# Attention with a mixture of experts: the value products of two head groups share one PSUM bank

**Profiler page.** One profiled execution on the slowest core, in us unless ns is written; L12 is line 12 of the kernel. 1 busy time (PEld: TensorE's weight loads), 2 busy tenths in 40 slices (PEclk: granted clock), 3 DMA queues, 4 the chain that ended last, 5 costly groups with the idle time before them and its releaser, 6 DMA issues.

```text
span 620.2 us, 13289 instructions
## 1 busy us (share of the span) xinstructions
PE 556.2 (90%) x4236; PEld 359.0 (58%) x4237; DVE 431.6 (70%) x910; ACT 312.2 (50%) x664; POOL 296.8 (48%) x341
## 2 busy tenths in 40 slices
PE   3497778988897999999999997899999999999995
PEld 1255333543352454444445443699999999987773
DVE  7777776587678677876777877355555555547886
ACT  2014445574475487775777775333333333345552
POOL 2021122133233458786786763076666644455442
PEclk9565787897798799997999996799999999999998
DMA  4713213102101103456131110122212222314664
GB/s 117 235 52 128 79 78 129 54 22 88 52 20 52 53 31 124 132 196 171 44 134 50 33 41 26 34 55 65 66 53 68 59 60 68 115 39 137 169 169 135
DMA packets 51577, 53.26 MB, mean 86 GB/s; under 512 B 5360, under 2 KB 38992, under 8 KB 51280
## 3 DMA queue, kind: packets, MB, share of 16 engines
q1 hardware_dynamic: 47184, 43.75, 22.6%
q0 software_dynamic: 4352, 8.95, 4.6%
HBM read 20.38 MB, written 17.90 MB: 62 GB/s over the span
## 4 chain that ended last, share of the span: by engine, by line
PE 70%; DVE 18%; issue 4%; DMA 3%; ACT 3%; DVEq 1%; SPq 0%; POOL 0%; ACTq 0%; POOLq 0%
PE av_bank L737 14%; PE mx_pair L686 10%; PE av_bank L875 8%; DVE neg_max L1295 6%; PE mx_pair L693 6%; PE st_banks L710 5%; PE st_banks L886 4%; DVE o_sb L1445 3%; PE mx_pair L751 3%; PE mx_pair L861 2%; ACT probs L1054 2%; PE mx_pair L862 2%; DMA out<-o_sb 2%; PE mx_pair L865 2%; PE mx_pair L864 2%
## 5 line engine op out<-in xcount | busy, mean ns | idle before, releaser
L1295 DVE TENSOR_REDUCE neg_max<-mx_pair 128x2 f32<-128x256 f32 (+3 forms) x256 | 202.8, 823 | 82.2 <-PE mx_pair L693 81.6
L1054 ACT ACTIVATE probs<-st_banks 128x512 f32<-128x512 f32 (+1 forms) x384 | 180.8, 524 | 117.7 <-PE st_banks L710 117.2
L686 PE MATMUL mx_pair<-k_st,q_st 31*128 31x256 f32 (+3 forms) x512 | 98.6, 423 | 29.9 <-DVE neg_max L1295 28.6
L686 PEld LDWEIGHTS mx_pair<-k_st,q_st 31*128 31x128 f32 x512 | 47.1, 200 | 127.8 <-DVE neg_max L1295 83.7
L591 POOL DMA_INDIRECT y_tok<-y_sb,y_rows x72 | 70.0, 972 | 78.3 <-ACT y_sb L1128 63.8
L710 PE MATMUL st_banks<-q_st,k_st 32*128 32x128 f32 (+3 forms) x512 | 100.2, 423 | 5.8 <-ACT probs L1054 5.8
L737 PE MATMUL av_bank<-probs,v 128*9 128x512 f32 (+3 forms) x1024 | 100.1, 489 | 0.0
L552 POOL DMA_INDIRECT sorted_x<-xn_rows,slot_idx x64 | 62.7, 979 | 15.0 <-issue 14.6
L509 POOL TENSOR_SCALAR_AFFINE_SELECT probs<-probs 128x1024 f32<-128x1024 f32 x32 | 36.4, 1138 | 62.3 <-ACT probs L1054 62.2
L693 PE MATMUL mx_pair<-mask_qk,ident_bf 128*128 128x128 bf16 (+1 forms) x384 | 66.1, 258 | 0.0
L1121 ACT ACTIVATE sg<-mx_pair 128x352 f32<-128x352 f32 x72 | 33.4, 463 | 63.3 <-PE mx_pair L866 63.3
(11 more groups left out here) (191 smaller groups left out, 919.1 us busy)
## 6 DMA issues: line engine op xcount, KB each, us to landing
sorted_x<-zeros SPq DMA_DIRECT2D x8, 580.5 KB, 3.8
xg<-sorted_x SPq DMA_DIRECT2D x36, 129.0 KB, 2.2
q_st<-q_hi SPq DMA_DIRECT2D x16, 256.0 KB, 2.5
k_st<-k_hi SPq DMA_DIRECT2D x16, 256.0 KB, 2.5
picked<-y_tok SPq DMA_DIRECT2D x16, 256.0 KB, 4.0
egu_lo<-in_e_gu SPq DMA_DIRECT2D x2, 1408.0 KB, 7.8
x_all<-in_x SPq DMA_DIRECT2D x8, 256.0 KB, 4.4
q_st<-q_lo SPq DMA_DIRECT2D x8, 256.0 KB, 2.7
```

Of the source, the lines that this page charges most:

```text
L686: pe.matmul(mx_pair[i % 2][:, k, lo:lo + w], q_st[buf][32 * j:32 * j + 31, g, qb * P:(qb + 1) * P], k_st[buf][32 * j:32 * j + 31, g, 0:w], ...
L1054: act.activation(dst, src, ACT.Exp, scale=SCALE).then_inc(st_free, 1)
L1295: ins = dve.tensor_reduce(neg_max[:, g, h:h + 2, qb], mx_pair[i % 2][:, :, lo:lo + (qb + 1) * P], AX.X, ALU.max, negate=True)
```

**Timings so far.**

| what | value |
|---|---|
| time, median of 3 runs | 628.49 us (625.11 to 633.05) |
| span of the profiled execution | 620.2 us |
| TensorE matmul busy | 556.2 us (90%) |
| VectorE busy | 431.6 us (70%) |
| ScalarE busy | 312.2 us (50%) |
| GpSimd busy | 296.8 us (48%) |
| chain that ended last | PE 70%, DVE 18%, issue 4%, DMA 3%, ACT 3% |

**Task.**

```python
x = L0_attn_x                                  # (8, 512, 128) float32
xn = layernorm(x)
# attention: 16 heads of 8, causal, softmax over keys, all in float32
h = xn @ W1 + b1                               # q, k, v of each head
w = softmax(mask(q @ k.T / sqrt(8)))           # (8, 16, 512, 512)
a = (w @ v) -> (8, 512, 128);  a = a @ Wp + bp
# experts: 8 experts of width 352, the best 2 per token, and a shared one
ffn = shared(xn) + sum over the 2 chosen experts of weight * expert(xn)
return x + a + ffn
```

**Modification.** The value products of an even group and of the odd group after it add into the same bank. The values lie in a wider buffer in which each head's weights are a window of 18 columns: 9 of its own and 9 of zeros, the zeros behind for an even group and ahead for an odd one. An odd group's first product no longer starts the bank anew. Eviction, the four transposes and the division run once for two groups, the division over twice the width; the last `turn` is gone. The buffers are cleared on GpSimd at the start. The columns of the value weights and the rows of the output weights are reordered on the host.

```diff
-        v9 = [sb(f"v9_{i}", [P, NB, H, DV], F32, attn) for i in range(2)]
+        VB = H // GP * DW
+        v_wide = [sb(f"v_wide{i}", [P, NB * (GP * VB + DW)], F32, attn) for i in range(2)]
+
+        def v_rows(i, kb, g, j):
+            at0 = kb * (GP * VB + DW) + g % GP * VB + (g // GP * HG + j) * DW
+            return v_wide[i][:, at0:at0 + DW]
...
+        def paired(s):
+
+            return s > GP and s % GP == 1
...
-                pool.memset(v9[i][:, :, :, D:DV], 1.0)
+                pool.memset(v_wide[i][:], 0.0).then_inc(v_cleared, 1)
+            pool.wait_ge(v_cleared, 2)
+            for i in range(2):
+                pool.memset(v_filled(i)[:, :, :, D], 1.0)
...
-                    if n:
-                        pe.wait_ge(av_out, n)
+                    if n >= GP and n % GP == 0:
+                        pe.wait_ge(av_out, n // GP)
...
-                    dst = av_bank[32 * j:32 * j + DV, kb * P:S]
+                    dst = av_bank[32 * j:32 * j + DW, kb * P:S]
...
-                    ins = pe.matmul(dst, v9[b % 2][:, kb, HG * g + j, :], src, start=(kb == 0), stop=(kb == 2), skip_group_check=True)
+                    ins = pe.matmul(dst, v_rows(b % 2, kb, g, j), src, start=(kb == 0 and n % GP == 0), stop=(kb == 2), skip_group_check=True)
...
-                if s >= 2:
-                    pe.wait_ge(av_out, s - 1)
+                if paired(s):
+                    pe.wait_ge(av_out, s // GP)
                     for k in range(NB):
-                        ins = pe.transpose(mx_pair[i % 2][:, 1, k * P:(k + 1) * P], av_sb[s % 2][:, k * P:(k + 1) * P], ident[:])
+                        ins = pe.transpose(mx_pair[i % 2][:, 1, k * P:(k + 1) * P], av_sb[:, k * P:(k + 1) * P], ident[:])
...
-                if s >= 1:
+                if s >= 1 and s % GP == 0:
                     results_out_of(s - 1)
...
-                if s >= 2:
+                if paired(s):
                     normalise(s - 2, pair[:, 1, :]).then_inc(mx_free, 1)
```

More of the change, by code:

```diff
@@ L43 @@
 DV = D + 1
+GP = 2
+DW = GP * DV
 STRIPS = 6
@@ L97, in max_fills @@
     order = []
-    for s in range(-2, GROUPS + 1):
+    for s in range(-2, GROUPS):
         units = [("M", s + 2, u) for u in range(NMX)] if s + 2 < GROUPS else []
@@ L193, in attention_moe_kernel, with v_rows_out, v_filled @@
             k_st[i] = sb(f"k_st{i}", [P, NG, S], F32R, attn)
-        v9 = [sb(f"v9_{i}", [P, NB, H, DV], F32, attn) for i in range(2)]
+        VB = H // GP * DW
[3 more added lines that the diff above has]
+            return v_wide[i][:, at0:at0 + DW]
+        def v_rows_out(b):
+            return v_wide[b % 2][:].rearrange("p (a r) -> p a r", r=VB + DV)[:, :, 0:VB].rearrange("p a (h c) -> p a h c", c=DW)[:, :, :, 0:D]
+        def v_filled(i):
+            return v_wide[i][:].rearrange("p (a r) -> p a r", r=VB + DV)[:, :, 0:VB].rearrange("p a (h c) -> p a h c", c=DW)
         probs = [sb(f"probs{i}", [P, 10, S], F32, attn) for i in range(2)]
         probs_by_block = [t[:, 4:8, :].rearrange("p c (h w) -> p c h w", w=P) for t in probs]
-        av_sb = [sb(f"av_sb{i}", [P, S], F32, attn) for i in range(2)]
+        av_sb = sb("av_sb", [P, S], F32, attn)
         a_tok = sb("a_tok", [P, NB, E], F32, attn)
@@ L202, in attention_moe_kernel @@
         m_row = [sb(f"m_row{g}", [HG * NB, P], F32R, attn) for g in range(NG)]
-        inv_sum = sb("inv_sum", [P, NB * HG], F32, attn)
+        inv_sum = sb("inv_sum", [P, NB * HG, GP], F32, attn)
         last_rows = sb("last_rows", [32, S], F32, attn)
@@ L263, in attention_moe_kernel @@
         st_full, st_free, mx_full, mx_free = (sem(n) for n in ("st_full", "st_free", "mx_full", "mx_free"))
+        v_cleared = sem("v_cleared")
         m_ready, masked, av_full, av_out, inv_done = (sem(n) for n in ("m_ready", "masked", "av_full", "av_out", "inv_done"))
@@ L334, in max_row_in @@
             def max_row_in(n):
-                if n < 3:
+                if paired(n - 1):
+                    sp.wait_ge(m_ready, n // GP - 1)
+                else:
                     sp.wait_ge(mx_free, reduced("T", n - 1))
-                else:
-                    sp.wait_ge(m_ready, n - 2)
                 b, g = divmod(n, NG)
@@ L905, in _ @@
             values(GROUPS - 1, 0)
-            turn(GROUPS)
             values(GROUPS - 1, 1)
@@ L915, in _ @@
             gate_up(0, load_columns(0), 1)
-            pe.wait_ge(av_out, GROUPS)
+            pe.wait_ge(av_out, GROUPS // GP)
             for k in range(NB):
-                ins = pe.transpose(bank[5][:, k * P:(k + 1) * P], av_sb[(GROUPS - 1) % 2][:, k * P:(k + 1) * P], ident[:])
+                ins = pe.transpose(bank[5][:, k * P:(k + 1) * P], av_sb[:, k * P:(k + 1) * P], ident[:])
             ins.then_inc(t_last, 1)
@@ L1014, in values_out @@
                     act.wait_ge(av_full, NG * (b - 1))
-                act.activation(v9[b % 2][:].rearrange("p n h c -> p (n h) c")[:, :, 0:D],
-                               st_banks[:, i % 3, :].rearrange("p (n d) -> p n d", d=D), ACT.Copy).then_inc(st_free, 1)
+                act.activation(v_rows_out(b), st_banks[:, i % 3, :].rearrange("p (a h d) -> p a h d", h=H // GP, d=D), ACT.Copy).then_inc(st_free, 1)
             def logits_out(half_of):
@@ L1057, in results_out_of @@
                 act.wait_ge(av_full, n + 1)
-                if n >= 2:
+                if n > GP:
                     act.wait_ge(mx_full, reduced("T", n))
-                act.activation(av_sb[n % 2][:], av_bank[:], ACT.Copy).then_inc(av_out, 1)
+                act.activation(av_sb[:], av_bank[:], ACT.Copy).then_inc(av_out, 1)
             act.wait_ge(consts, 1)
@@ L1300, in normalise @@
                 b, g = divmod(n, NG)
-                sums = o.rearrange("p (n c) -> p n c", c=32)
-                dve.reciprocal(inv_sum[:], sums[:, :, D]).then_inc(inv_done, 1)
-                dve.wait_ge(inv_done, n + 1)
+                g -= 1
+                rows = o.rearrange("p (m c) -> p m c", c=32)[:, :, 0:DW].rearrange("p m (t c) -> p m t c", c=DV)
+                dve.reciprocal(inv_sum[:], rows[:, :, :, D]).then_inc(inv_done, 1)
+                dve.wait_ge(inv_done, n // GP + 1)
                 if g == 0 and b:
                     dve.wait_ge(st_full, used_up("feat", b - 1))
-                return dve.tensor_tensor(a_tok[:, :, g * HG * D:(g + 1) * HG * D].rearrange("p n (h d) -> p n h d", d=D),
-                                         o.rearrange("p (n h c) -> p n h c", h=HG, c=32)[:, :, :, 0:D],
-                                         inv_sum[:].rearrange("p (n h) -> p n h", h=HG)[:, :, :, None].broadcast_to([P, NB, HG, D]), ALU.mult)
+                return dve.tensor_tensor(a_tok[:].rearrange("p n (j e) -> p (n j) e", e=NG * D)[:, :, g * D:(g + GP) * D].rearrange("p m (t d) -> p m t d", d=D),
+                                         rows[:, :, :, 0:D], inv_sum[:, :, :, None].broadcast_to([P, NB * HG, GP, D]), ALU.mult)
             def turned(s):
@@ L1317, in turned @@
                     ins = dve.tensor_copy(m_row[n % NG][:], pair[0:HG * NB, 0, 0:P])
-                    ins.then_inc(mx_free if s < 2 else m_ready, 1)
-                if s >= 2:
+                    ins.then_inc(m_ready if paired(s) else mx_free, 1)
+                if paired(s):
                     normalise(s - 2, pair[:, 1, :]).then_inc(mx_free, 1)
@@ L1370, in _ @@
                 split_weights(x)
-            turned(GROUPS)
             def x_low(t, par):
@@ L1481 @@
     b1 = np.asarray(L0_attn_b1).reshape(1, NG, HG, 3, D)
+    v_cols = (0, 2, 1, 3, 4)
     w1, b1 = (np.stack([w[:, :, :, 0].transpose(0, 2, 3, 1).reshape(-1, E), w[:, :, :, 1].transpose(0, 2, 3, 1).reshape(-1, E),
-                        w[:, :, :, 2].reshape(-1, E)], axis=1) for w in (w1, b1))
+                        v], axis=1) for w, v in (
+        (w1, w1[:, :, :, 2].reshape(E, NG // GP, GP, HG, D).transpose(v_cols).reshape(E, E)),
+        (b1, b1[:, :, :, 2].transpose(0, 2, 1, 3).reshape(1, E))))
     b1 = b1[0].transpose(1, 0)
+    w_out = np.asarray(L0_attn_Wp).reshape(NG, HG, D, E).transpose(1, 0, 2, 3).reshape(E, E)
     e_gu = np.stack([np.asarray(L0_ffn_expert_gate), np.asarray(L0_ffn_expert_up)], axis=1).transpose(3, 0, 1, 2)
@@ L1487 @@
     laid_out = {
-        "x": np.asarray(L0_attn_x), "w_qkv": w1, "b_qkv": b1, "w_out": np.asarray(L0_attn_Wp),
+        "x": np.asarray(L0_attn_x), "w_qkv": w1, "b_qkv": b1, "w_out": w_out,
         "b_out": np.asarray(L0_attn_bp).reshape(E, 1), "gate_w": np.asarray(L0_ffn_gate_w).transpose(1, 0),
```

**Effect.** The edit saved 0.51% of the run time.

The changed kernel takes 623.82 us (619.4 to 627.02, 20 runs) against 627.69 us (621.24 to 633.53, 20 runs): ratio 0.9949, 95% interval 0.9924 to 0.9973, which is 3.2 us less (1.7 to 4.8). The ratios in this document leave out runs in a slower state, more than 1.5% above the fastest run of the same kernel, so they differ a little from the quotients of the medians (here 3.9 us).

The account below looks back on a forecast made before the run. VectorE's maxima were taken to bound full-clock steps, TensorE the lower-clock ones. Slow transposes 4 us, other transposes 0.5, eviction 1 and last division about 0.5 summed to 6 us less, near 622.5 us, range 614 to 629.

Parts of the forecast that it names:

- the mechanism: Each step's wait for VectorE's 1.23 us maxima: removed transposes gain about 0.04 us at full clock, about 0.7 at the lower.
- slow transposes: Attention steps at the lower clock: some 12 of 31 turns slow, about half lose their transposes, 6 x 0.7 = 4 us.
- The term that was left out: End of the attention stage: only the last division was counted there, about 0.5 us less; no separate gain for transposes.
- The eviction: ScalarE's 0.60 us eviction before the transposes goes from odd steps, most hiding it behind a projection; counted as 1 us.
- The division and the padding: VectorE's 0.5 us division yields nothing within the stage, hidden behind the next scores; padded weights stream the same columns.
- The rival, that new waits lower the clock: TensorE's new 0.4 us waits lower its granted clock, everything slows, time ends near 632 us; no chance of its own given.

**Why the prediction was right, and where its sum was off.**

The prediction said that TensorE's transposes at full clock hide behind a VectorE reduction, that only those at the lower clock would pay, and that the time would fall by 6 us to 622.5. Measured were 623.82 us and 3.2 us less (1.7 to 4.8): the mechanism held, and the size came out at about half. That the time itself was nearly hit is partly luck: the 6 us were taken from 628.49 us, which 20 runs put at 627.69, and the range of 614 to 629 holds those 627.69 us too, so no change at all would also have lain in it.

- **Main cause of the 0.5%.** Half of the transposes are gone, and they pay only where TensorE, not VectorE, ended the slot, the stretch of a step from the transpose of its row maxima (the turn) to the load of the next scores. With transposes that nothing reads put back into the even steps, and nothing else undone, the time was 626.02 us, ratio 0.9996 to the kernel before (0.9965 to 1.0027): 2.9 us of the 3.2 by the ratios, 0.5 to 5.4 by an estimate from the two intervals. With the second eviction put back instead, it stayed at 623.5 us, ratio 0.9955 (0.9921 to 0.9988).
- **Why it is not more.** At full clock the slot took 1.53 to 1.54 us before the change, after it, and with transposes put back: VectorE's 1.23 us reduction of the bank pair that TensorE needs next fills it. Removing 0.44 us of TensorE work left 0.44 us of TensorE idle. Two such sets in place of one made the slot 1.90 us, so the wait had room for just one. With the reduction cut to 0.69 us, over 256 of the 512 keys, in both kernels the same removal shortened the slot from 1.46 to 1.02 us. So all 31 sets of the kernel before stood on its chain, and of those that went, the ones at full clock were worth next to nothing, as the prediction said, up to the end of the stage.
- **The term that was mis-sized: slow transposes.** The prediction inferred 12 slow turns of 31 from a chain share rounded to 3%, and 6 x 0.7 = 4 us from the half that goes. The chain of the kernel before, read piece by piece, holds 17.1 us in transposes and not 18.6, and 8 sets of four that took longer than 0.44 us (0.61 to 1.05 us). Of these, those that the change removes are step 2's, step 8's and the last turn's; the other five stand in odd steps, which keep theirs. The slots of steps 2 and 8 shortened by 0.19 and 0.60 us: 0.8 us, not 4, and some of that is the clock, which rose earlier in these two slots of the changed kernel's profile (granted clock in step 8: 0.62 before, 0.91 after). The price of one slow set, 0.7 us, was about right: slots almost wholly at the lower clock took 2.67 us with it and 1.87 without, 0.80 us. What stayed behind in them was TensorE's own work and not, as the prediction had it, VectorE's wait.
- **The term that was left out: the end of the stage.** Step 30 and the last turn have no reduction of maxima to wait for, so their transposes go in full: 0.44 and 1.05 us on the chain before. From the turn of step 30 to the exponents that its scores release, the chain took 2.42 us before and 1.99 after. (The last value products end at 389.9 us, so the stage lasts longer than the "little after 370 us" of the page before.) The prediction had 0.5 us of gain there, for the division alone; but the last division, twice as wide, stands on the chain in both kernels and grew by 0.24 us. The chain before, and the last two lines the chain after:

```profile
82.97 0.61 PE mx_pair L751 x4
...
157.13 0.85 PE mx_pair L751 x4
...
369.40 0.44 PE mx_pair L751 x4
...
387.02 1.05 PE mx_pair L751 x4
...
394.23 0.27 DVE inv_sum L1302
...
394.52 0.30 DVE a_tok L1306
...
396.91 0.37 DVE inv_sum L1322
...
397.31 0.44 DVE a_tok L1326
```

  Together 0.19 + 0.60 + 0.44 + 1.05 - 0.24 = 2.0 us, inside the measured interval. This is read from one profile of each kernel; no run tests the last turn's 1.05 us by itself. The remaining 1.2 us is not resolved from the positions of the low-clock stretches, which move from run to run.
- **The eviction.** It was given 1 us. With it put back the odd steps 15, 19 and 23 grew by 0.02 to 0.04 us, an estimated 0.4 us over the stage; the time of the whole kernel did not show it, and would not have shown 1 us either.
- **The division and the padding.** Within the stage the wider reciprocal and multiply took 0.34 and 0.43 us against 0.23 and 0.29, while TensorE made the next scores. The value products' weight loads went from a mean of 91 to 100 ns with 18 columns for 9 (89 to 97 at full clock), and at full clock eight products of 128x384 took 0.83 and 0.84 us. The Trainium skill, "TensorE: Matmul & The Clock Gate", section "LDWEIGHTS (loading the stationary operand)", lets the load grow with its columns, by an estimated 7.5 ns for 9 more; the 8 ns at full clock agree, the total of 89 does not follow from its formula.
- **What would have paid.** VectorE's one reduction cut from 1.23 to 0.69 us in the kernel before, with every transpose kept, gave 8.9 us by the medians of few runs (ratio 0.9875, 0.9808 to 0.9942, or 3.6 to 12.0 us): probably more than the whole change. It is a probe, as it leaves half of the keys out of some maxima. The Trainium skill, "Perfetto Trace Analysis", section "Identifying the Most-Contended Engine", warns that TensorE's matmul occupancy is a poor measure of how near it is to its limit, and takes the share of weight loads, beside the rate of useful arithmetic, instead: here matmuls show 90%, weight loads 58% and VectorE 70%, and the run agrees in so far as relieving VectorE paid.
- **The rival, that new waits lower the clock, finds no support.** The time did not go up to the 632 us that it named. The mean granted clock over the 20 runs of the changed kernel was 0.903, with single runs from 0.891 to 0.921, and over the 40 runs of the kernel before that were taken beside the experiments 0.898; so the changed kernel's clock was not the lower one.

**What to carry to other kernels.**

Before pricing an instruction that goes, look at what releases the next one on its engine: if that is another engine that ends at the same moment, its time becomes idle time, and the chain's share of it is no forecast. Then read where the slow pieces stand: a share of the whole does not say whether they lie in the part that goes. Steps that lack the other engine's work, such as the last ones of a pipeline, have no such shadow and are to be counted by themselves. Where all engines are nearly in balance, cutting one bound shows the next at once, as GpSimd did here when the reduction was cut. And compare slots only at the same granted clock.

**What was unexpected of the hardware.**

The lower clock moves the limit from one engine to another within the same program: TensorE's four transposes go from 0.44 to 0.85 us while VectorE's reduction stays at 1.23 us, so work that costs nothing at one clock (slot 1.53 us with it, 1.54 without) costs nearly its whole time at the other (2.67 and 1.87 us). And where the low stretches fall can reverse two profiled executions (620.2 and 623.2 us) against their medians (627.69 and 623.82 us).
